# A macaron block on one core: gated first-layer rows kept in their PSUM bank until the product with tanh, and all engine orders remade

## The diff under test

The gated row is no longer written to ag in SBUF but in place, into the PSUM bank of H. The product with tanh reads it from there and writes ag. The wait for GpSimd's subtraction two rows earlier (f_gl), which guards ag, moves from the gated row to the product. The bank of an H is free for the next matmul after the product (f_g), not after the gated row (f_a). All tables of orders are new. The number of idle matmuls goes from 115 to 126: before it is Z12, Z6, Z22, Z15, Z15, Zg3, Zg9, Zg5, Zg4, Zg5 in HEAD and Zg4, Zg4, Zg2, Zg2, Z4, Z3 in TAIL, after it Z10, Z6, Z15, Z3, Z16, Z12, Zg3, Zg6, Zg5, Zg6, Zg2 in HEAD and Zg1, Zg4, Zg9, Zg4, Zg3, Zg5, Zg4, Z9, Z3 in TAIL; there are none in ORDER. Of the tables the steady loop of PE and DVE is shown; the others are remade in the same way.

```diff
 
 ORDER = {
     "PE": """
-pH1-4 P0-5 S3-5 O0-6 pH2-4 P1-5 S4-5 pH3-4 O1-6 pY0-4 pH4-4 S5-5 pY1-4 P2-5 pH5-4 P3-5 pY2-4 S6-5 pH6-4 qX0-6
-pY3-4 qX1-6 S7-5 pY4-4 P4-5 qL-6 U3-5 pH7-4 pH8-4 pY5-4 P5-5 S8-5 qH0-6 pY6-4 S9-5 qC-6 P6-5 qH1-6 pY7-4 pY8-4
-P7-5 S10-5 pX0-3 qH2-6 S11-5 qY0-6 P8-5 U7-5 qH3-6 pX1-3 P9-5 qH4-6 S12-5 pL-3 qY1-6 aX0-4 S13-5 aX1-4 qY2-6
-P10-5 qY3-6 Q00-4 Q01-4 qH5-6 P11-5 S14-5 qH6-6 qH7-6 Q10-4 U11-5 V0-4 S15-5 P12-5 Q11-4 qY4-6 qH8-6 P13-5 qY5-6
-pC-3 qY6-6 P14-5 pH0-3 P15-5 S0-4 qY7-6 S1-4 U15-5 qY8-6 S2-4 V1-4
+V1-5 qY8-7 pH1-4 S2-5 O0-6 P0-5 pH2-4 S3-5 pY0-4 O1-6 S4-5 P1-5 pH3-4 pY1-4 P2-5 pH4-4 pH5-4 S5-5 pH6-4 pY2-4
+P3-5 qX0-6 pY3-4 S6-5 P4-5 qX1-6 pY4-4 S7-5 qL-6 U3-5 pH7-4 P5-5 pY5-4 S8-5 pH8-4 qH0-6 P6-5 pY6-4 qC-6 S9-5
+qH1-6 pY7-4 pY8-4 S10-5 P7-5 pX0-3 qH2-6 U7-5 S11-5 P8-5 qY0-6 qH3-6 pX1-3 qH4-6 P9-5 S12-5 pL-3 aX0-4 aX1-4
+qY1-6 qY2-6 S13-5 P10-5 Q00-4 Q01-4 qH5-6 qH6-6 S14-5 V0-4 P11-5 qY3-6 P12-5 U11-5 Q10-4 P13-5 pC-3 qH7-6 qY4-6
+qY5-6 S15-5 qH8-6 P14-5 pH0-3 qY6-6 Q11-4 P15-5 S0-4 qY7-6 S1-4 U15-5
 """,
...
     "DVE": """
-mx2-5 ctl1-6 ri1-5 vl1-5 mx3-5 aR0-6 pa1-4 VS-5 pg1-4 ri2-5 mx4-5 pa2-4 pg2-4 ri3-5 aR1-6 pa3-4 qN1-6 pg3-4
-mx5-5 pa4-4 pg4-4 pN1-3 pa5-4 mx6-5 ri4-5 qxl0-6 pg5-4 pa6-4 qxl1-6 ri5-5 pg6-4 mx7-5 ri6-5 qLr-6 qLq-6 pa7-4
-qR1-6 pg7-4 mx8-5 qR2-6 pa8-4 pg8-4 mx9-5 ri7-5 qa0-6 ri8-5 qg0-6 pT-4 mx10-5 aN1-4 ri9-5 qa1-6 pxl0-3 qg1-6
-qa2-6 mx11-5 qg2-6 ri10-5 qa3-6 pxl1-3 qg3-6 mx12-5 qa4-6 pLr-3 pLq-3 axl0-4 axl1-4 mx13-5 pR1-3 ri11-5 ql00-4
-qg4-6 ql01-4 ri12-5 ctl0-5 qa5-6 qg5-6 qa6-6 ri13-5 qg6-6 mx14-5 qa7-6 ql10-4 qg7-6 mx15-5 ql11-4 vl0-4 ri14-5
-pR2-3 ri15-5 qa8-6 qg8-6 mx0-4 mx1-4 ri0-4 pa0-3 pg0-3 qT-6
+ri15-6 qa8-7 qg8-7 mx0-5 pa0-4 ri0-5 pg0-4 mx1-5 ql11-5 ctl1-6 qT-7 ri1-5 vl1-5 mx2-5 pa1-4 aR0-6 pg1-4 pa2-4
+mx3-5 pg2-4 VS-5 mx4-5 ri2-5 aR1-6 qN1-6 pa3-4 ri3-5 pg3-4 pN1-3 pa4-4 pg4-4 mx5-5 ri4-5 pa5-4 pg5-4 pa6-4
+qxl0-6 mx6-5 ri5-5 pg6-4 qxl1-6 ri6-5 mx7-5 qLr-6 qLq-6 qR1-6 pa7-4 mx8-5 pg7-4 pa8-4 qR2-6 pg8-4 ri7-5 mx9-5
+ri8-5 qa0-6 qg0-6 pT-4 mx10-5 aN1-4 qa1-6 ri9-5 qg1-6 pxl0-3 qa2-6 ri10-5 qg2-6 mx11-5 qa3-6 pxl1-3 qg3-6 qa4-6
+mx12-5 qg4-6 pLr-3 pLq-3 axl0-4 axl1-4 pR1-3 ql00-4 ql01-4 ri11-5 ri12-5 mx13-5 ctl0-5 qa5-6 pR2-3 qa6-6 qg5-6
+ri13-5 qg6-6 mx14-5 vl0-4 ql10-4 ri14-5 qa7-6 mx15-5 qg7-6
 """,
...
@@ -996,27 +996,25 @@
                     e = int(s[2])
                     n = nth(s, b)
                     g = NE * n + e
-                    k = g % NG
                     dve.wait_ge(f_t, g + 1)
-                    wait(dve, f_gl, g + 1 - NG)
                     hbk = bank("%sH%d" % (s[0], e), b)
                     if g == 0:
                         dve.wait_ge(w_b1, 2)
                     if e == 0:
-                        nc.vector.tensor_scalar(ag[:, k, :], hbk, b1[:, 0:1], None, ALU.add).then_inc(f_a, 1)
+                        nc.vector.tensor_scalar(hbk, hbk, b1[:, 0:1], None, ALU.add).then_inc(f_a, 1)
                     else:
                         m = (e - 1) % 4
                         if (s[0], b) in by_pe:
                             dve.wait_ge(f_gk, E * (s[0] == "q") + e)
                         else:
                             dve.wait_ge(f_gate[m], 32 * ns(s, b) + 16 * ((e - 1) // 4) + 16)
-                        nc.vector.scalar_tensor_tensor(ag[:, k, :], hbk, b1[:, e:e + 1], gate[:, m, :],
-                                                       ALU.add, ALU.mult).then_inc(f_a, 1)
+                        nc.vector.scalar_tensor_tensor(hbk, hbk, b1[:, e:e + 1], gate[:, m, :], ALU.add, ALU.mult).then_inc(f_a, 1)
                 elif s[1] == "g":
                     g = NE * nth(s, b) + int(s[2])
                     k = g % NG
                     dve.wait_ge(f_a, g + 1)
-                    nc.vector.scalar_tensor_tensor(ag[:, k, :], tt[:, g % NTT, :], 1.0, ag[:, k, :],
+                    wait(dve, f_gl, g + 1 - NG)
+                    nc.vector.scalar_tensor_tensor(ag[:, k, :], tt[:, g % NTT, :], 1.0, bank("%sH%s" % (s[0], s[2]), b),
                                                    ALU.add, ALU.mult).then_inc(f_g, 1)
                 elif s[1] == "T":
                     n = nth(s, b)
@@ -1072,7 +1070,7 @@
                     elif v[1] == "C":
                         pe.wait_ge(f_cth, nth(v, vb_) + 1)
                     else:
-                        pe.wait_ge(f_a, NE * nth(v, vb_) + int(v[2]) + 1)
+                        pe.wait_ge(f_g, NE * nth(v, vb_) + int(v[2]) + 1)
                 return bank(s, b)
 
             def three(dst, ah, al, bh, bl, start, stop, **kw):
```

More of the change, by code:

```diff
@@ L30 @@
[L30 to L34, removed]
+ph15-6 qgh8-7 qh11-5 ex0-5 cth1-6 vh1-5 pgh0-4 ex1-5 pt1-4 ex2-5 pt2-4 pgh1-4 ph0-5 pgh2-4 ph1-5 ex3-5 pt3-4
@@ L35 @@
+ex4-5 ph2-5 pgh3-4 pt4-4 qN2-6 pt5-4 pt6-4 ph3-5 pgh4-4 qxh0-6 ex5-5 pgh5-4 qxh1-6 ex6-5 qen-6 ph4-5 pgh6-4
+ex7-5 ph5-5 pt7-4 pt8-4 ex8-5 pgh7-4 qcr-6 ph6-5 qct-6 pgh8-4 qt0-6 pN2-3 qt1-6 qgh0-6 ph7-5 ex9-5 ex10-5 pxh0-3
+qt2-6 cth0-5 ph8-5 qgh1-6 qt3-6 pxh1-3 qgh2-6 qt4-6 aN2-4 ph9-5 ex11-5 axh0-4 pen-3 axh1-4 ex12-5 qgh3-6 ph10-5
+qh00-4 qgh4-6 qh01-4 qt5-6 ex13-5 qt6-6 ph11-5 ph12-5 qgh5-6 vh0-4 ph13-5 pcr-3 qh10-4 ex14-5 pct-3 qt7-6 qgh6-6
+ex15-5 ph14-5 qt8-6 qgh7-6 pt0-3
 """,
     "DVE": """
-mx2-5 ctl1-6 ri1-5 vl1-5 mx3-5 aR0-6 pa1-4 VS-5 pg1-4 ri2-5 mx4-5 pa2-4 pg2-4 ri3-5 aR1-6 pa3-4 qN1-6 pg3-4
@@ L48 @@
+pgl2-3 pn2-4 qrs-5 pgl3-3 pn3-4 pn4-4
 """,
     "SP": """
-ST01-5 psp0-4 psp1-4 psp2-4 psp3-4 QW1-5 psp4-4 psp5-4 psp6-4 ST10-5 psp7-4 ST11-5 qG1-6 OUT-7 qsp0-6 qsp1-6
-qsp2-6 qsp3-6 qsp4-6 qsp5-6 qsp6-6 LX-2 qsp7-6 QW0-4 ST00-4 pG1-3
+psp6-5 ST10-6 psp7-5 ST11-6 qG1-7 OUT-8 qsp0-7 qsp1-7 qsp2-7 qsp3-7 LX-3 qsp4-7 qsp5-7 qsp6-7 QW0-5 qsp7-7
+ST00-5 pG1-4 ST01-5 psp0-4 psp1-4 psp2-4 psp3-4 psp4-4 QW1-5 psp5-4
 """,
@@ L66 @@
-qH7=0 P13=1 qH8=0 V0=2 pH0=3 qY5=0 P14=1 pC=3 qY6=0 Q11=2 P15=1 S0=2 qY7=0
+Wt=0 Z10=0 pX0=0 pX1=0 Z6=0 pL=0 pH0=0 pH1=0 pH2=0 Z15=0 pC=0 pB0=0 pB1=0 Z3=0 pY0=0 pB2=0 pB3=0 pH3=0 pH4=0
+pY1=0 pB4=0 pH5=0 pY2=0 pH6=0 pB5=0 pY3=0 pB6=0 pH7=0 pB7=0 pY4=0 pH8=0 pY5=0 pX0=1 pY6=0 pY7=0 pX1=1 pY8=0 pL=1
+pH0=1 Z16=0 aX0=0 aX1=0 Z12=1 pC=1 Q00=0 Q01=0 V0=0 pH1=1 V1=0 pH2=1 pY0=1 pH3=1 Q10=0 pY1=1 pH4=1 pY2=1 Q11=0
+pH5=1 pH6=1 S0=0 pY3=1 S1=0 pH7=1 S2=0 pY4=1 pX0=2 P0=0 S3=0 pH8=1 P1=0 S4=0 pY5=1 S5=0 pX1=2 P2=0 pY6=1 S6=0
@@ new lines @@
+P3=0 pL=2 pY7=1 P4=0 S7=0 U3=0 pY8=1 pH0=2 P5=0 Zg3=0 P6=0 S8=0 Zg6=0 S9=0 Zg5=0 P7=0 S10=0 aX0=1 pC=2 aX1=1
+U7=0 P8=0 Q00=1 S11=0 Q01=1 P9=0 pH1=2 pH2=2 S12=0 Q10=1 S13=0 P10=0 pH3=2 S14=0 P11=0 pY0=2 S15=0 U11=0 P12=0
+Q11=1 pY1=2 P13=0 pH4=2 V0=1 pH5=2 P14=0 pY2=2 P15=0 S0=1 U15=0 S1=1 V1=1 O0=0 O1=0 P0=1 S2=1 pH6=2 S3=1 P1=1
+pY3=2 pH7=2 S4=1 pY4=2 S5=1 P2=1 qX0=0 qX1=0 pY5=2 S6=1 P3=1 pH8=2 qL=0 qH0=0 S7=1 P4=1 pY6=2 qH1=0 U3=1 S8=1
+Zg6=1 P5=1 pY7=2 Zg2=1 P6=1 S9=1 qC=0 pY8=2 P7=1 S10=1 P8=1 U7=1 S11=1 qH2=0 S12=1 P9=1 pX0=3 qH3=0 qY0=0 pX1=3
@@ L77 @@
[L77 to L81, removed]
+pN2=0 Wh1s=0 Whrw=0 pxh0=0 pxh1=0 Wh1r=0 Wh1t=0 pen=0 Wh2s=0 pt0=0 pt1=0 Wh2r=0 Wh2t=0 pct=0 pgh0=0 pt2=0 pK0=0
@@ new lines @@
+pK1=0 pgh1=0 pK2=0 Whvo=0 pt3=0 pt4=0 pgh2=0 pK3=0 Whqk=0 pgh3=0 pt5=0 pK4=0 pK5=0 pgh4=0 pt6=0 pN2=1 pgh5=0
+pt7=0 pK6=0 pgh6=0 pK7=0 pt8=0 pgh7=0 pxh0=1 pgh8=0 pxh1=1 pen=1 pt0=1 aN2=0 axh0=0 axh1=0 pcr=1 qh00=0 pct=1
+qh01=0 pgh0=1 vh0=0 pt1=1 pt2=1 pgh1=1 vh1=0 pgh2=1 qh10=0 pt3=1 pN2=2 pt4=1 pgh3=1 qh11=0 pgh4=1 pt5=1 ex0=0
+pt6=1 pgh5=1 ex1=0 pt7=1 ex2=0 pgh6=1 ph0=0 pxh0=2 ex3=0 pt8=1 ph1=0 pxh1=2 pgh7=1 ph2=0 pgh8=1 ex4=0 ph3=0
+ex5=0 pen=2 ph4=0 ex6=0 ex7=0 ph5=0 ph6=0 pt0=2 ex8=0 aN2=1 ph7=0 axh0=1 pcr=2 axh1=1 ex9=0 cth0=0 pct=2 ph8=0
@@ new lines @@
+ex10=0 qh00=1 qh01=1 ph9=0 pt1=2 ex11=0 pgh0=2 ex12=0 pgh1=2 ph10=0 pt2=2 pt3=2 ph11=0 ex13=0 ph12=0 qh10=1
+qh11=1 pgh2=2 ex14=0 ph13=0 ex15=0 vh0=1 pt4=2 ph14=0 pgh3=2 ph15=0 pt5=2 pgh4=2 cth1=0 ex0=1 vh1=1 ex1=1 ph0=1
+pt6=2 ex2=1 ph1=1 pgh5=2 qN2=0 ex3=1 pt7=2 qxh0=0 ph2=1 qxh1=0 pgh6=2 ex4=1 pt8=2 ex5=1 ph3=1 qt0=0 qen=0 pgh7=2
+pgh8=2 ex6=1 ex7=1 ph4=1 ph5=1 ex8=1 ph6=1 qcr=0 ex9=1 qct=0 ph7=1 qgh0=0 qt1=0 ex10=1 ph8=1 pN2=3 qt2=0 qgh1=0
+pxh0=3 cth0=1 qt3=0 ph9=1 ex11=1 pxh1=3 qgh2=0 qt4=0 aN2=2 qgh3=0 ph10=1 axh0=2 axh1=2 qh00=2 ph11=1 qh01=2
@@ L82 @@
+ex12=1 pen=3 qgh4=0 ex13=1 qt5=0 qt6=0 ph12=1 qh10=2 qgh5=0 ex14=1 qt7=0 qgh6=0 ex15=1 vh0=2 ph13=1 qt8=0 pcr=3
+qgh7=0 qgh8=0 ph14=1 pct=3 qh11=2 ph15=1 ex0=2 pt0=3 pgh0=3
 """,
     "DVE": """
[L84 to L86 removed]
@@ L92 @@
[L92 to L96, removed]
+pN1=0 Wl1s=0 Wlrw=0 pxl0=0 pxl1=0 Wl1r=0 pLr=0 pLq=0 pR1=0 Wl2s=0 pa0=0 pg0=0 pR2=0 Wl2r=0 Wl1t=0 pa1=0 pg1=0
@@ new lines @@
+pa2=0 pg2=0 pN1=1 pa3=0 Wl2t=0 pa4=0 pg3=0 pg4=0 Wb=0 pa5=0 pa6=0 pg5=0 Wlvo=0 pg6=0 pa7=0 pg7=0 pa8=0 pg8=0
+Wlqk=0 pxl0=1 pxl1=1 pT=0 aN1=0 pLr=1 pLq=1 pR1=1 pa0=1 axl0=0 pg0=1 pR2=1 axl1=0 ql00=0 ql01=0 vl0=0 pN1=2
+pa1=1 pg1=1 pa2=1 vl1=0 pg2=1 VS=0 pa3=1 pg3=1 ql10=0 pa4=1 pg4=1 ql11=0 pa5=1 mx0=0 pg5=1 mx1=0 ri0=0 pa6=1
```

(68 more changed lines are left out.)

212 lines of the change are left out of this document (68 added, 144 removed).

## The computation

```python
def _L0_ffn_ref(X, routing_W, expert_bias, sW1, sb1, sW2, sb2, rW1, rb1, rW2, rb2):
    shared = jax.nn.silu(X @ sW1 + sb1) @ sW2 + sb2
    logits = jnp.einsum('btd,ed->bte', X, routing_W) + expert_bias
    activation = jnp.sqrt(jax.nn.softplus(logits))
    top_vals, top_idx = jax.lax.top_k(activation, K)          # K = 2
    combine = jnp.sum(jax.nn.one_hot(top_idx, E, dtype=X.dtype) * top_vals[..., None], axis=-2)
    Xf, cf = X.reshape(-1, d), combine.reshape(-1, E)
    hdn = jax.nn.silu(jnp.einsum('nd,edh->enh', Xf, rW1) + rb1[:, None, :])
    y = jnp.einsum('enh,ehd->end', hdn, rW2) + rb2[:, None, :]
    routed = jnp.einsum('ne,end->nd', cf, y).reshape(B, T, d)
    return shared + routed
...
x = x + 0.5 * _L0_ffn_ref(_layernorm(x), ...)
x = x + _L0_attn_ref(_layernorm(x), Wq, Wk, Wv, Wo)     # windowed softmax attention
x = x + 0.5 * _L0_ffn_ref(_layernorm(x), ...)
```

## Where the time went without the edit

| | before |
|---|---|
| time, median of 3 runs | 1582.12 us (1581.32 to 1584.08) |
| time of the profiled execution, and its span | 1572.42 us, 1570.7 us |
| TensorE busy (PE) | 1497.5 us, 95% |
| VectorE busy (DVE) | 1269.7 us, 81% |
| ScalarE busy (ACT) | 1112.5 us, 71% |
| GpSimd busy (POOL) | 826.5 us, 53% |
| chain that ended last | PE 53%, DVE 22%, issue 12%, POOL 9%, ACT 4% |

### One profiled run, no edit

One profiled execution on the slowest core, in us unless ns is written; L12 is line 12 of the kernel. 1 busy time (PEld: TensorE's weight loads), 2 busy tenths in 40 slices (PEclk: granted clock), 3 DMA queues, 4 the chain that ended last, 5 costly groups with the idle time before them and its releaser, 6 DMA issues.

```text
span 1570.7 us, 41167 instructions
## 1 busy us (share of the span) xinstructions
PE 1497.5 (95%) x13833; PEld 1356.1 (86%) x13833; DVE 1269.7 (81%) x4813; ACT 1112.5 (71%) x3416; POOL 826.5 (53%) x791
## 2 busy tenths in 40 slices
...
GB/s 119 54 163 154 131 100 144 109 151 111 114 129 118 156 89 149 116 112 138 109 153 119 128 126 100 158 87 152 119 121 136 116 138 93 130 107 124 94 68 28
DMA packets 260916, 187.15 MB, mean 119 GB/s; under 512 B 150681, under 2 KB 221778, under 8 KB 260706
## 3 DMA queue, kind: packets, MB, share of 16 engines
...
## 4 chain that ended last, share of the span: by engine, by line
PE 53%; DVE 22%; issue 12%; POOL 9%; ACT 4%; DMA 0%; ACTq 0%; DVEq 0%; POOLq 0%
PE gb L1080 9%; PE gb L1082 8%; PE gb L1081 8%; PE yb L1080 5%; PE yb L1081 5%; PE yb L1082 5%; PE ptb L1158 4%; PE sb_ L1149 4%; POOL pr L655 3%; POOL gl L672 3%; DVE ag L1019 3%; PE cxb L1177 2%; DVE ag L1013 2%; DVE pr L942 2%; POOL sq L666 2%
## 5 line engine op out<-in xcount | busy, mean ns | idle before, releaser
L672 POOL TENSOR_TENSOR gl<-ag,gh 128x512 fp32r<-128x512 f32 x288 | 390.5, 1358 | 342.3 <-ACT gh L775 339.1
L655 POOL TENSOR_TENSOR pr<-pr,rinv 128x512 f32<-128x512 f32 x256 | 289.9, 1134 | 292.9 <-DVE rinv L950 292.7
L728 ACT ACTIVATE pr<-pr,mx 128x128 f32<-128x128 f32 x1024 | 396.4, 392 | 13.7 <-DVE mx L942 12.8
L1080 PE MATMUL yb<-w2h,gh 128*128 128x256 f32 x1152 | 340.5, 296 | 3.1 <-POOL gl L672 2.9
L1081 PE MATMUL yb<-w2h,gl 128*128 128x256 f32 x1152 | 327.9, 285 | 0.0
L1082 PE MATMUL yb<-w2l,gh 128*128 128x256 f32 x1152 | 327.1, 284 | 0.0
L942 DVE CUSTOM_DVE_ANT_0 pr<-sb_,mask 128x128 f32<-128x128 f32 x1024 | 235.2, 285 | 60.3 <-PE ptb L1158 32.9
L775 ACT ACTIVATE gh<-ag 128x512 fp32r<-128x512 f32 x288 | 180.2, 626 | 143.8 <-DVE ag L1019 72.6
L1019 DVE SCALAR_TENSOR_TENSOR ag<-tt,ag 128x512 f32<-128x512 f32 x288 | 261.2, 909 | 3.9
L790 ACT ACTIVATE tt<-gb,b1half 128x512 f32<-128x512 f32 x288 | 194.5, 682 | 86.9 <-PE gb L1082 82.9
L1013 DVE SCALAR_TENSOR_TENSOR ag<-gb,b,gate 128x512 f32<-128x512 f32 x256 | 190.0, 743 | 77.6 <-ACT tt L790 39.0
...
## 6 DMA issues: line engine op xcount, KB each, us to landing
...
ks<-qk_dram SPq DMA_DIRECT2D x256, 128.0 KB
qs<-qk_dram SPq DMA_DIRECT2D x512, 64.0 KB
...
```

What stands on the lines that cost most here:

```text
L655: nc.gpsimd.tensor_tensor(pr[:, k], pr[:, k], rinv[:, k, :].unsqueeze(2).to_broadcast([P, NP, P]), ALU.mult).then_inc(a_pn, 1)
L672: nc.gpsimd.tensor_tensor(gl[:, k, :], ag[:, k, :], gh[:, k, :].bitcast(F32), ALU.subtract).then_inc(f_gl, 1)
L728: nc.scalar.activation(pr[:, k, r, :], pr[:, k, r, :], ACT.Exp, bias=mx[:, k, r:r + 1], scale=-1.0, accum_out=rsum[:, k, r:r + 1]).then_in ...
L1080: nc.tensor.matmul(dst, ah, bh, start=start, stop=False, **kw)
```

## Expected

The prediction took TensorE to bound the kernel. From 1582.1 us it took 8 us for fewer waits and 1 us for the new tail, and added 2 us for the later bank: 1575 us, range 1561 to 1590 us.

## Timing with the edit

Run time went down by 4.0%.

| | before | after |
|---|---|---|
| time, median (lowest to highest) | 1583.1 us (1581.32 to 1584.71, with a fourth run) | 1520.39 us (1519.78 to 1520.46, 4 runs) |
| ratio, 95% interval | | 0.9603 [0.9587, 0.9620] |
| span of the profiled execution | 1570.7 us | 1518.7 us |
| TensorE busy, idle | 1497.5, 73.2 us | 1486.0, 32.7 us |
| VectorE busy | 1269.7 us | 1157.5 us |

The kernel is 4.0% faster. The profiled execution of before, at 1572.42 us, lies 10.7 us under its own median, so the two traces show 52.0 of the 62.7 us: 40.5 us are idle time of TensorE that went away, 11.5 us are TensorE's busy time.

The account below looks back on a forecast made before the run.

Parts of the forecast that it names:

- the step that TensorE bounds the kernel and gains by waiting less for VectorE: Mid-span, TensorE is busy 192 to 195 us of every 200, VectorE 160 to 170; only TensorE's idle time can be gained.
- -8 - 1 + 2 = -7 us: Whole kernel: 8 us less waiting for VectorE, 1 us from the new tail, 2 us lost to the bank's later return.
- The step that VectorE's relief, with the new orders, takes about a fifth of 43 us of waits, some 8 us: TensorE's waits for combine weights (30.3 us) and scores (12.9 us): VectorE's 48 us relief and new orders save some 8 us.
- The mean of 909 ns: Product with tanh, two SBUF operands: reading its row from PSUM should bring 909 to about 743 ns, 48 us less VectorE.
- The step that the gated row stops waiting for the subtraction, as that wait moves to the product: On VectorE, the gated row no longer waits for GpSimd's subtraction, the product does; no size was given.
- The step that the bank is given back 0.8 to 1 us later, at 2 us: PSUM bank of H, freed after the product, three banks rotating: slack exists, as gated-row waits cost TensorE some 2 us; costs 2 us.
- The strongest case for slower: Later bank return stalls first-layer matmuls in many of 288 rows, 14 us, gain halved: 1592 us; chance of slower 0.27.
- The step that the kernel can gain only TensorE's idle time of 73 us: Whole span: no matmul of the computation is removed, so only TensorE's 73 us of idle time can be gained.
- The steps that put the idle matmuls and the gated row's write in place at nothing: Idle matmuls, 115 to 126, fall where TensorE would wait anyway; the gated row's in-place PSUM write changes no time: both nothing.

## Review

### Why the prediction was wrong

The kernel became 4.0% faster, 1520.4 us for a forecast of 1575 us with a range from 1561 to 1590 us. The direction was right, and so was the step that TensorE bounds the kernel and gains by waiting less for VectorE. The sizes were off, as follows.

**The main cause.** The gain of 63 us is mostly two effects of some 30 us each. First, the product of the gated row with tanh had two SBUF operands and was often held up by GpSimd: 651 to 1801 ns before, and 114 of the 288 took over 790 ns, each of them started during a GpSimd operation of 128x512 and ended 545 to 551 ns after it; 653 to 692 ns after. With the row in SBUF and then in PSUM, the new orders and the late return of the bank in both and nothing else changed, the kernel took 1578.2 and 1551.4 us, ratios 0.9990 and 0.9802 to the kernel before: 27 to 30 us. Second, the wait for GpSimd's subtraction, moved from the gated row to the product, gave 31 us more (1551.4 to 1520.4 us). The later return of the PSUM bank took 13 us back, and the new orders with the old code give 16 us. But the new orders also make the late bank cheap: with the old orders that one edit cost 110 us, and the whole new code on the old orders took 1645.1 us, 3.9% slower than before. Summed, the runs give -16 - 30 - 31 + 13 = -64 us, where the prediction had -8 - 1 + 2 = -7 us.

**The step that VectorE's relief, with the new orders, takes about a fifth of 43 us of waits, some 8 us.** This is the term that was furthest off: the runs give 16 us for the orders and 27 to 30 us for the product's new operand. VectorE's busy time fell by 112 us, not 48. The product gave 65 us of it, as it went to 681 and not to 743 ns; most of the rest are small routing operations with SBUF operands, which the new orders keep apart from GpSimd: one of 128x256, the mask of ties, went from 1004 to 425 ns in the mean, and with the new orders and the old code it already took 428 ns at the most. The waits for the combine weights and the scores, which the prediction took a fifth of, did go, but by the orders alone: from 44 to 10 us, with the row still in SBUF. That gave only 16 us of time, since other waits grew and TensorE's busy time rose by 11 us.

The hold-ups of the product cost time elsewhere. They stretch the chain from the product over the high part and GpSimd's low part to the second layer's matmul, and they delay the product that frees a bank; putting the row in PSUM, with all else equal, cut TensorE's waits for the product from 23 to 11 us, its idle time by 18 us and its busy time by 7 us. Two more kernels show the price directly: 288 one-element operations with two SBUF operands, ahead of the products, cost 30 us more than the same 288 with an operand in PSUM, which cost nothing. The mean of 909 ns was read as the cost of the operand's place; the least, median and greatest durations, 651, 693 and 1801 ns, would have told of waits.

**The step that the gated row stops waiting for the subtraction, as that wait moves to the product.** It was named and priced at nothing, without a reason. The trace of before has 22.0 us of VectorE's idle time put down to it:

```profile
DVE ag L1013 <- POOL gl L672: 22.0, 14, 4.2
```

With the wait put back ahead of the gated row in the new kernel, and nothing held up, that idle time was 37.0 us and the kernel took 1551.4 us: 31 us.

**The step that the bank is given back 0.8 to 1 us later, at 2 us.** In the trace of before the product ends 2.1 us after its gated row in the mean, 1.3 us in the median and 10.3 us at the most, as other steps of VectorE stand between the two. The late bank costs 13 us with the new orders and 110 us with the old. The small waits for the gated row before, some 3 us, were no measure of slack: they showed that the bank was free early enough then, not by how much. The strongest case for slower, in which the later return stalls the first-layer matmuls for 14 us, had the right size for this term with the new orders, and far too little for the old ones, where waits for the product reached 94 us.

**The step that the kernel can gain only TensorE's idle time of 73 us.** In the traces idle time fell by 40.5 us, and busy time by 11.5 us too. Neither is a fixed amount, as the last section shows.

**The steps that put the idle matmuls and the gated row's write in place at nothing.** The row took 750 for 743 ns, 2 us in all, as put. The idle matmuls were not tried alone; what they do is part of the 16 us of the orders.
